# Turning a tile's softmax scales after its last value products, and three GpSimd products at other places

## The chip, the cores and the metric

One Trainium2 chip, the same program on all of its 8 cores. The metric is the device time of the slowest core, in microseconds. Engines are named as in the profile: PE is TensorE (PEld its weight loads), DVE VectorE, ACT ScalarE, POOL GpSimd, SP SyncE. Each engine runs its own queue in order and waits on semaphores.

## The reference

Tokens (4, 1024, 128) go through two layers; each layer adds an attention and a feed-forward branch to its input. The first layer, which the change touches, is a causal softmax attention with 8 heads of 64 and a gate per head:

```python
t = tokens * rsqrt(mean(tokens * tokens) + eps) * rms_w
gates = sigmoid(t @ w_gates)
q, k, v = t @ wq, t @ wk, t @ wv                        # per head
attn = softmax(where(causal, q @ k.T * scale, -max))
out = (attn @ v) * gates
pred_values = sum over heads of out @ wo
```

Its other branch is `r * (relu(k)**2 @ W_v)` with shifted tokens. The second layer is a gated delta-rule recurrence over the tokens behind a causal convolution of four taps, and a feed-forward branch whose weights are binarised: `bw = mean(abs(w)) * sign(w)`, used as `w + (bw - w)`.

## The kernel before

Two cores share one batch of 1024 tokens: each computes the keys and values of all of its rows and returns 512 rows. A core holds 8 tiles of 128 queries. The attention runs over 32 steps p, tile `p // 4`, pair of heads `p % 4`; a loop over slots p = 0 to 33, written in the same form on each engine, sets the order by hand. There is no scheduler: what stands in a slot's code is the order in the engine's queue. `extras(k)`, with k = 2p and 2p + 1, puts other work between the steps (the ffn branch, the second half of the projections, the turned binarised weights, the front of the second layer); the tables `QUAD`, `PROJECT_AT`, `BINARISED_AT` and `FRONT` say which k gets what.

A step goes through four engines. TensorE makes the scores of two heads (L1554, with a mask, L1561). VectorE takes the negated maxima (L2203). ScalarE makes the exponentials into Pbuf, with their sums into rs (L1005). TensorE turns Pbuf in blocks of 128 (L1537), first for head 0 (`turn_part(p, 0)`), a slot later for head 1. VectorE copies the first (L2070), ScalarE the second (L996), both to PT. TensorE then makes the value products (L1574, `weighted_values`) into bank 5. For p < 16 (tiles 0 to 3) scores are made a slot ahead; from p = 16 on they fill two banks a head, and are made in their own slot.

After a tile's fourth step come its scales. In the slot p = 4, 8, ... VectorE makes the reciprocal of the sums and spreads it times the gates into gsb, 128x512 (L2182, L2186, `gs_ready`). TensorE transposes gsb in four blocks into bank 6 (L1589, `turn_scales`, `R_turned`). ScalarE copies that to Rn (L1013, `copy_scales`, `R_ready`). VectorE multiplies bank 5 by Rn (L2195, `scaled_rows`, `OT_ready`). In the slot behind, TensorE multiplies by wo (L1605, `attention_out`), which for tile 0 also waits for VectorE's clamp of the ffn gates (L1725), and VectorE adds it to X (L2174).

Bank 6 serves much else, so its users wait for `R_ready`: the mixed product of the ffn (L1100) with the gates (L1064) behind it, k = 8; the hidden product, k = 19; the projection (L1139), k = 25; the turned weights (L1150), k = 33; control, k = 41; and tokens, k = 49.

GpSimd, in this order, makes the shift and squares of the ffn (L504, L505, L510), the products of the binarised weights in hT (L522 to L529, needed by TensorE at k = 33), the taps product (L534, needed by the second layer's convolution behind the attention), memsets, and then the front of the second layer, of which the first is the clearing of Px (L547), after the scores of p = 15.

Of the kernel before, what the change touches and what calls it, by code (L numbers as in the profile page):

```python
# [6 lines left out]
ALU = mybir.AluOpType  # L7
# [6 lines left out]
P = 128  # L14
# [8 lines left out]
def build(nc, A, out):  # L23
# [28 lines left out]
    with ExitStack() as ctx:  # L52
# [68 lines left out]
        def S(name):  # L121
            name = shared.get(name, (name,))[0]
            if name not in sems:
                sems[name] = ctx.enter_context(nc.semaphore(name))
            return sems[name]
# [232 lines left out]
        def last_of(p):  # L358
            return p // PAIRS - 1 if p and p % PAIRS == 0 else None
# [49 lines left out]
        def kk_bank(s, h):  # L409
            return 4 + h if s else 6  # L410


        QUAD = {"k0": 1, "relu0": 2, "er0": 3, "xn1": 4, "turn1": 5, "turned1": 6, "v2_0": 8, "fo0": 9, "eg1": 10, "values1": 12,
                "values1b": 14, "mixed1": 13, "sign": 14, "alpha": 14, "G1": 13, "ramp": 16, "k1": 19, "relu1": 20, "er1": 21,
                "v2_1": 22, "fo1": 23}

# [60 lines left out]
        def _(g):  # L477
# [40 lines left out]

            g.wait_ge(S("sign_ready"), 3)
            g.wait_ge(S("alpha_ready"), 2)  # L520
            for t in range(FT):
                g.tensor_tensor(w12s[:, 0, t * D:(t + 1) * D], w12s[:, 0, t * D:(t + 1) * D],  # L522
                                alpha[:, t:t + 1].to_broadcast([P, D]), ALU.mult)
# [5 lines left out]
            g.tensor_tensor(w12[:, :, :], w12[:, :, :], w12s[:, :, :], ALU.add).then_inc(S("bin_ready"), 1)  # L529


            g.wait_ge(S("taps_loaded"), 16)
            g.wait_ge(S("sign_ready"), 3)
            g.tensor_tensor(taps[:, :, :, :], taps[:, :, :, :],  # L534
                            w_in[:, :].rearrange("p (i d) -> p i d", i=3).unsqueeze(2).to_broadcast([P, 3, 4, D]), ALU.mult).then_inc(S("bin_step"), 1)
            g.memset(ones[:, :], 1.0)
            g.memset(qkv_in[:, :, :], 0.0)
            g.memset(Dc[:, :, :], 0.0)
# [6 lines left out]
            def clear(buffer, tiles):  # L545
                g.wait_ge(S("scores_done"), tiles * ROW)
                g.memset(buffer, 0.0).then_inc(S("back_zero"), 1)  # L547
# [15 lines left out]
            def front_conv(s):  # L563
                g.wait_ge(S("qkv2_ready"), count("qkv2_ready", s))
                for k in (2, 1, 0):
                    if k < 2:
                        g.wait_ge(S(f"conv2_{k + 1}"), count(f"conv2_{k + 1}", s))
                    tt(sq[:, 0, :, :].rearrange("p g t -> p (g t)"), qkv_in[:, 1, k:k + CH * P],
                       conv_w[:, 2, k:k + 1].to_broadcast([P, CH * P]), ALU.mult, f"conv2_m{k}")
                    g.wait_ge(S(f"conv2_m{k}"), count(f"conv2_m{k}", s))  # L570
                    tt(cy[:, 2, :, :], cy[:, 2, :, :], sq[:, 0, :, :], ALU.add, f"conv2_{k}")
# [93 lines left out]


            clear(Px, 4)
            front_conv(0)
            front_gates(0, 0)
            front_decays(0, 0)  # L670
# [18 lines left out]
        def _(act):  # L689
# [292 lines left out]
            def extras(k):  # L982
                quad_slot(k)
                if k in PROJECT_AT:
                    place_q(1, PROJECT_AT.index(k))
                if k in BINARISED_AT:
                    turn_binarised(BINARISED_AT.index(k))
                front_slot(k)
# [20 lines left out]
            def copy_scales(tile):  # L1009
                act.wait_ge(S("R_turned"), tile + 1)  # L1010
                if tile:
                    act.wait_ge(S("OT_ready"), tile)
                act.activation(Rn[:, :], bank(6), ACT.Copy).then_inc(S("R_ready"), 1)  # L1013


            for p in range(SLOTS):
                if p:
                    extras(2 * p - 1)
                if last_of(p) is not None and p < NP:
                    copy_scales(last_of(p))  # L1020
                if 1 <= p <= NP:
                    for part in range(parts(p - 1)):
                        copy_turned(p - 1, part)
                if p == NP:
                    copy_scales(last_of(p))
                if p < NP:
                    exponentials(p, 0)
                    exponentials(p, 1)
                extras(2 * p)
            extras(2 * SLOTS - 1)  # L1030

# [3 lines left out]
        def _(pe):  # L1035
# [585 lines left out]
            for p in range(SLOTS):  # L1621
                for those in scores_in(p):
                    scores(those)
                if last_of(p) is not None and p < NP:
                    turn_scales(last_of(p))
                if 1 <= p <= NP:
                    for part in range(parts(p - 1)):
                        turn_part(p - 1, 1, part)
                if p == NP:
                    turn_scales(last_of(p))  # L1630
                if p == NP + 1:
                    b_y(0, (0,))
                if out_of(p) is not None:
                    attention_out(out_of(p))
                extras(2 * p)
                if 1 <= p <= NP:
                    weighted_values(p - 1)
                if p < NP:
                    for part in range(parts(p)):
                        turn_part(p, 0, part)  # L1640
                extras(2 * p + 1)
# [730 lines left out]
```

## Time and profile before

| | us |
|---|---|
| median of 3 runs | 335.83 (335.63 to 336.03) |
| profiled execution, device time | 335.85 |
| its span, slowest core (core 0) | 334.1 |
| spans of the 8 cores | 330.2 to 334.1 |
| PE / DVE / ACT / POOL busy, core 0 | 270.1 / 207.4 / 135.3 / 68.3 |

The span runs from the first to the last instruction; the device time holds 1.75 us more. Busy times overlap, so they don't add up to the span. The granted clock is TensorE's; 1.00 in the rows is the upper of its two levels (2.4 GHz), 0.50 the lower (1.2 GHz).

### The profile page before, as it was taken

Reading aid. Unit: us, or ns where it says so; the run is one execution under the profiler, and the core shown is the slowest. Engines: PE = TensorE matmul, PEld = TensorE weight load, DVE = VectorE, ACT = ScalarE, POOL = GpSimd, SP = SyncE. Lnnn points to the kernel's source line nnn. Section 1 sums busy time; section 2 is a strip of 40 time slices with the busy share of each in tenths; the row PEclk is TensorE's granted clock in tenths of the full one; section 3 lists DMA queues with packets and bytes.
Section 4 is the critical chain, followed back from the end, with each engine's and each line's share of the span. In section 5 each row is a group of like instructions: output and inputs, shape, how many; then the busy total and the mean of one; then the engine's idle time right before and its main releaser. Section 6 shows DMA issues by size and latency. Waiting matters only on the chain.

```text
span 334.1 us, 6607 instructions; the slowest of 8 cores (330.2 to 334.1 us)
## 1 busy us (share of the span) xinstructions
PE 270.1 (81%) x2597; PEld 189.8 (57%) x2597; DVE 207.4 (62%) x478; ACT 135.3 (40%) x315; POOL 68.3 (20%) x70
## 2 busy tenths in 40 slices
PE   0398779979589889999899999976975897598873
PEld 0244465446355566577567766666763365597761
DVE  2625544673735367497955589996674688673455
ACT  1223431524333546649544544472153338025101
POOL 2200120000980100093503000040042107510000
PEclk9999975969859999999999999997998599799855
DMA  4880000000000000000000000000000000000001
GB/s 117 186 194 1 2 1 0 2 0 0 2 0 0 2 0 4 0 2 2 0 2 3 3 2 1 2 0 2 0 0 4 2 1 0 2 0 4 2 2 32
DMA packets 9566, 4.84 MB, mean 14 GB/s; under 512 B 5184, under 2 KB 9152, under 8 KB 9536
## 3 DMA queue, kind: packets, MB, share of 16 engines
q1 hardware_dynamic: 9536, 4.42, 5.6%
q8 instruction: 21, 0.34, 0.5%
q14 instruction: 9, 0.07, 0.1%
HBM read 4.15 MB, written 0.26 MB: 13 GB/s over the span
## 4 chain that ended last, share of the span: by engine, by line
PE 60%; DVE 22%; ACT 9%; issue 5%; DMA 2%; POOL 1%; SPq 0%; ACTq 0%; DVEq 0%
PE ps_all L1554 8%; PE ps_all L1574 8%; PE ps_all L1537 7%; PE ps_all L1305 6%; PE ps_all L1139 5%; PE ps_all L1192 4%; PE ps_all L1605 3%; DVE nb L2203 3%; PE ps_all L1379 2%; ACT Pbuf L1005 2%; ACT PT L996 2%; DVE terms L2088 2%; DVE gsb L2186 2%; PE ps_all L1091 2%; DMA X<-in_L_attn_tokens_dram 2%
## 5 line engine op out<-in xcount | busy, mean ns | idle before, releaser
L2203 DVE TENSOR_REDUCE nb<-ps_all 128x1 f32<-128x128 f32 (+7 forms) x64 | 45.4, 751 | 21.2 <-PE ps_all L1561 21.0
L1574 PE MATMUL ps_all<-PT,V 128*64 128x128 f32 x576 | 40.4, 286 | 10.2 <-ACT PT L996 9.9
L1537 PE MATMUL ps_all<-ident,Pbuf 128*128 128x128 f32 x288 | 46.7, 291 | 2.2 <-ACT Pbuf L1005 1.4
L2070 DVE COPY PT<-ps_all 128x384 f32<-128x384 f32 (+3 forms) x48 | 25.3, 554 | 36.4 <-PE ps_all L1537 36.2
L1005 ACT ACTIVATE Pbuf<-ps_all,nb 128x128 f32<-128x128 f32 (+7 forms) x64 | 46.9, 743 | 1.8 <-DVE nb L2203 1.7
L996 ACT ACTIVATE PT<-ps_all 128x384 f32<-128x384 f32 (+3 forms) x48 | 21.9, 488 | 59.3 <-PE ps_all L1537 59.2
L1574 PEld LDWEIGHTS ps_all<-PT,V 128*64 128x64 f32 x576 | 32.5, 141 | 18.1 <-issue 17.3
L1554 PE MATMUL ps_all<-K,Qp 64*128 64x512 f32 (+3 forms) x192 | 41.4, 537 | 0.1
L1537 PEld LDWEIGHTS ps_all<-ident,Pbuf 128*128 128x128 f32 x288 | 32.6, 146 | 9.3 <-issue 5.0
L1554 PEld LDWEIGHTS ps_all<-K,Qp 64*128 64x128 f32 x192 | 16.5, 193 | 15.4 <-issue 14.4
L1379 PEld LDWEIGHTS ps_all<-St,Qp 128*128 128x128 f32 x62 | 13.0, 244 | 11.5 <-DVE St L2009 7.8
L1192 PE MATMUL ps_all<-x1T_last,taps 128*128 128x512 f32 x24 | 15.3, 748 | 1.6 <-DVE Lc L1945 0.9
L1379 PE MATMUL ps_all<-St,Qp 128*128 128x32 f32 x62 | 13.5, 304 | 2.3 <-DVE St L2009 2.3
L2088 DVE TENSOR_TENSOR terms<-Tt,Lt 128x2 f32<-128x2 f32 (+14 forms) x30 | 14.7, 491 | 0.4
L510 POOL TENSOR_TENSOR ce<-cy 128x512 f32<-128x512 f32 x2 | 2.1, 1039 | 57.0 <-ACT cy L716 57.0
L2009 DVE TENSOR_TENSOR St<-ps_all,Bc 128x32 f32<-128x32 f32 x31 | 5.9, 190 | 12.5 <-PE ps_all L1379 11.8
L1013 ACT ACTIVATE Rn<-ps_all 128x512 f32<-128x512 f32 x8 | 4.8, 598 | 21.4 <-PE ps_all L1589 21.3
L1005 ACT ACTIVATION_READ_ACCUMULATOR Pbuf<-ps_all,nb 128x1 f32 x64 | 13.3, 208 | 0.0
L2062 DVE COPY K<-ps_all 128x512 f32<-128x512 f32 x8 | 5.5, 692 | 12.2 <-PE ps_all L1139 12.2
L1561 PEld LDWEIGHTS ps_all<-causal,identb 128*128 128x128 bf16 x64 | 3.7, 98 | 15.8 <-issue 15.3
L781 ACT ACTIVATE ce<-ce 128x512 f32<-128x512 f32 x15 | 9.5, 631 | 7.8 <-DVE ce L1868 7.4
L1605 PE MATMUL ps_all<-wo_sb,xT_OT 128*128 128x128 f32 x64 | 11.1, 331 | 0.7 <-DVE eg L1725 0.7
(260 smaller groups left out, 476.5 us busy)
## 6 DMA issues: line engine op xcount, KB each, us to landing
taps<-taps_dram SPq DMA_DIRECT2D x1, 768.0 KB, 5.6
X<-in_L_attn_tokens_dram SPq DMA_DIRECT2D x2, 256.0 KB, 4.2
hT<-in_L_ffn_w_dram SPq DMA_DIRECT2D x2, 256.0 KB, 6.1
kqT<-in_L_attn_wv_dram SPq DMA_DIRECT2D x1, 256.0 KB, 4.3
wq_sb<-in_L_attn_wq_dram SPq DMA_DIRECT2D x1, 256.0 KB, 5.1
wk_sb<-in_L_attn_wk_dram SPq DMA_DIRECT2D x1, 256.0 KB, 6.4
wo_sb<-in_L_attn_wo_dram SPq DMA_DIRECT2D x1, 256.0 KB, 6.9
Tt<-unit_dram SPq DMA_DIRECT2D x1, 256.0 KB, 5.6
```

What stands on the lines that cost most here:

```text
L996: act.activation(turned_weights(p, 1)[:, first * P:last * P], turn_bank(part)[:, 0:(last - first) * P], ACT.Copy).then_inc(S("PTb_copied"), 1)
L1005: act.activation(weights_of(p, hh)[:, 0:W], heads_banks(p, hh)[:, 0:W], ACT.Exp, bias=nb[:, u:u + 1], accum_out=rs[:, u:u + 1]).then_inc(S ...
L1192: ins = pe.matmul(bank(qkv_bank(1, i)), taps[:, i, k, :], x1T_last[:, k:k + CH * P], start=(k == 0), stop=(k == 3))
L1305: return pe.matmul(bank(at)[:, c:c + m], lhs[:, i, :], flat[:, i * n:i * n + m], start=True, stop=True)
L1379: pe.matmul(state_bank(s), Ax[:, n % NB, n // NB, :], St[:, state_before(s, n), :], start=True, stop=True).then_inc(S(f"AS{n}_done"), 1)
L1537: ins = pe.transpose(turn_bank(part)[:, (j - first) * P:(j - first + 1) * P], weights_of(p, hh)[:, j * P:(j + 1) * P], ident[:, :])
L1554: pe.matmul(heads_banks(p, hh)[:, c * 512:c * 512 + w], Qp[r, tile, pair, :], K[r, pair, c * 512:c * 512 + w], start=True, stop=False)
L1574: ins = pe.matmul(bank(5)[64 * hh:64 * hh + 64, pair * P:(pair + 1) * P], V[:, j, (2 * pair + hh) * E:(2 * pair + hh + 1) * E], turned_wei ...
L1605: ins = pe.matmul(out_bank(tile)[:, 0:P], OT[:, pair * P:(pair + 1) * P], wo_sb[:, pair, :], start=(pair == 0), stop=(pair == PAIRS - 1))
L2070: v.tensor_copy(turned_weights(p, 0)[:, first * P:last * P], turn_bank(part)[:, 0:(last - first) * P]).then_inc(S("PTa_copied"), 1)
L2088: v.tensor_tensor(part, Tt[:, 0:i, :, 0:i].rearrange("p c b j -> p b c j"), Lt[:, 0:i, :, i].rearrange("p j b -> p b j").unsqueeze(2).to_b ...
L2203: v.tensor_reduce(nb[:, u:u + 1], heads_banks(p, hh)[:, 0:W], AX.X, ALU.max, negate=True).then_inc(S("max_ready"), 1)
```

## The change

In all tiles but the last, `turn_scales` on TensorE moves from ahead of `turn_part(p - 1, 1)` to behind `weighted_values(p - 1)`; `copy_scales` on ScalarE moves from ahead of the copy of the turned weights to behind the two exponentials of p. `v2_0` goes from 8 to 9, so that tile 0's mixed product and gates stand behind the moved transposes and not ahead of them. On GpSimd the weight products wait in addition for the third `gs_ready`, and the taps product goes behind the clearing of Px. VectorE's order is the same.

```diff
-        QUAD = {... "v2_0": 8, "fo0": 9, ...
+        QUAD = {... "v2_0": 9, "fo0": 9, ...
...
             g.wait_ge(S("sign_ready"), 3)
             g.wait_ge(S("alpha_ready"), 2)
+            g.wait_ge(S("gs_ready"), 3)
             for t in range(FT):
...
-            g.wait_ge(S("taps_loaded"), 16)
-            g.wait_ge(S("sign_ready"), 3)
-            g.tensor_tensor(taps[:, :, :, :], taps[:, :, :, :],
-                            w_in[:, :].rearrange("p (i d) -> p i d", i=3).unsqueeze(2).to_broadcast([P, 3, 4, D]), ALU.mult).then_inc(S("bin_step"), 1)
             g.memset(ones[:, :], 1.0)
...
             clear(Px, 4)
+            g.wait_ge(S("taps_loaded"), 16)
+            g.tensor_tensor(taps[:, :, :, :], taps[:, :, :, :],
+                            w_in[:, :].rearrange("p (i d) -> p i d", i=3).unsqueeze(2).to_broadcast([P, 3, 4, D]), ALU.mult).then_inc(S("bin_step"), 1)
             front_conv(0)
```

On ScalarE:

```diff
-                if last_of(p) is not None and p < NP:
-                    copy_scales(last_of(p))
                 if 1 <= p <= NP:
...
                     exponentials(p, 1)
+                if last_of(p) is not None and p < NP:
+                    copy_scales(last_of(p))
                 extras(2 * p)
```

On TensorE:

```diff
-                if last_of(p) is not None and p < NP:
-                    turn_scales(last_of(p))
                 if 1 <= p <= NP:
...
                     weighted_values(p - 1)
+                if last_of(p) is not None and p < NP:
+                    turn_scales(last_of(p))
                 if p < NP:
```

TensorE in slot 4 (tile 0's scales), from the scores of p = 5 to those of p = 6. Pbuf are the exponentials, PT the turned ones, gsb the scales; L1100 is the mixed product, L1064 the gates. Before:

```order
39 L1561 MATMUL ps_all<-causal,identb 128x128 x2
40 L1589 MATMUL ps_all<-ident,gsb 128x128 x4
41 L1537 MATMUL ps_all<-ident,Pbuf 128x128
42 L1100 MATMUL ps_all<-qk_n,ce 128x128 x4
43 L1064 MATMUL ps_all<-wg_sb,TT 128x8 x4
44 L1574 MATMUL ps_all<-PT,V 64x128 x2
45 L1537 MATMUL ps_all<-ident,Pbuf 128x128 x2
46 L1554 MATMUL ps_all<-K,Qp 128x256 x2
```

And what moves there:

```order
-L1589 MATMUL ps_all<-ident,gsb 128x128 x4
-L1537 MATMUL ps_all<-ident,Pbuf 128x128
+L1537 MATMUL ps_all<-ident,Pbuf 128x128
+L1574 MATMUL ps_all<-PT,V 64x128 x2
+L1589 MATMUL ps_all<-ident,gsb 128x128 x4
+L1537 MATMUL ps_all<-ident,Pbuf 128x128 x2
 L1100 MATMUL ps_all<-qk_n,ce 128x128 x4
 L1064 MATMUL ps_all<-wg_sb,TT 128x8 x4
-L1574 MATMUL ps_all<-PT,V 64x128 x2
-L1537 MATMUL ps_all<-ident,Pbuf 128x128 x2
 L1554 MATMUL ps_all<-K,Qp 128x256 x2
```

The scales now stand behind the value products, and the mixed product and the gates behind the turned weights of p = 4.

TensorE in slot 12 (tile 2's scales), from the scores of p = 13 to the projection:

```order
 L1561 MATMUL ps_all<-causal,identb 128x128 x2
-L1589 MATMUL ps_all<-ident,gsb 128x128 x4
 L1537 MATMUL ps_all<-ident,Pbuf 128x128 x3
 L1574 MATMUL ps_all<-PT,V 64x128 x6
+L1589 MATMUL ps_all<-ident,gsb 128x128 x4
 L1537 MATMUL ps_all<-ident,Pbuf 128x128 x4
 L1139 MATMUL ps_all<-TT,wq_sb 128x512
```

The transposes moved past three turned blocks of p = 11 and its value products. Slots 8, 16, 20, 24 and 28 change in this way too.

ScalarE in the same slot:

```order
-L1013 ACTIVATE Rn<-ps_all 128x512
 L996 ACTIVATE PT<-ps_all 128x384
 L1005 ACTIVATE Pbuf,rs<-ps_all,nb 128x512 x2
+L1013 ACTIVATE Rn<-ps_all 128x512
 L770 ACTIVATE Qp<-ps_all 128x4x128
```

The copy of the scales moved past the copy of the turned weights and two exponentials.

## Rows read from the trace of the kernel before

**Rows 1.** The page's chain by engine, and the cores view.

```profile
PE 60%; DVE 22%; ACT 9%; issue 5%; DMA 2%; POOL 1%; SPq 0%; ACTq 0%; DVEq 0%
...
core 0: 334.1 us, clock 0.900
...
core 6: 333.5 us, clock 0.901
```

**Rows 2.** Who waited for whom, TensorE, 40 to 230 us: total, times, longest.

```profile
PE ps_all L1589 <- DVE gsb L2186: 7.4, 3, 4.4
```

**Rows 3.** Timeline of core 3, tile 0's boundary: start, us, engine, line, operation.

```profile
44.39 0.66 PE L1589 MATMUL ps_all<-ident,gsb 128*128 128x128 f32 x4 [1.30 <-DVE gsb L2186]
...
45.82 1.13 PE L1100 MATMUL ps_all<-qk_n,ce 128*128 128x128 f32 x8 [0.67 <-ACT Rn L1013]
...
47.68 0.44 PE L1574 MATMUL ps_all<-PT,V 128*64 128x128 f32 x4
...
48.41 0.70 PE L1554 MATMUL ps_all<-K,Qp 64*128 64x256 f32 x4
...
51.09 1.50 PE L1605 MATMUL ps_all<-wo_sb,xT_OT 128*128 128x128 f32 x8 [1.52 <-DVE eg L1725]
```

**Rows 4.** Timeline of core 1, tile 1's boundary.

```profile
64.03 0.28 PE L1561 MATMUL ps_all<-causal,identb 128*128 128x128 bf16 x2
...
66.03 0.66 PE L1589 MATMUL ps_all<-ident,gsb 128*128 128x128 f32 x4 [1.71 <-DVE gsb L2186]
...
67.73 0.66 PE L1574 MATMUL ps_all<-PT,V 128*64 128x128 f32 x8 [0.83 <-ACT PT L996]
...
68.80 0.92 PE L1554 MATMUL ps_all<-K,Qp 64*128 64x384 f32 x4
```

**Rows 5.** Timeline of core 0, tile 2's boundary.

```profile
87.74 0.28 PE L1561 MATMUL ps_all<-causal,identb 128*128 128x128 bf16 x2
88.22 1.38 DVE L1738 TENSOR_TENSOR X<-X,sq 128x512 f32<-128x512 f32 x1
89.13 2.67 POOL L529 TENSOR_TENSOR hT<-hT 128x1024 f32<-128x1024 f32 x1
...
89.75 2.60 DVE L2186 TENSOR_TENSOR gsb<-rinv,G 128x512 f32<-128x512 f32 x1
91.76 3.88 POOL L534 TENSOR_TENSOR taps<-taps,w_in 128x1536 f32<-128x1536 f32 x1
...
92.40 1.11 PE L1589 MATMUL ps_all<-ident,gsb 128*128 128x128 f32 x4 [4.37 <-DVE gsb L2186]
```

**Rows 6.** Timeline of core 0, tile 4's boundary: its value products.

```profile
144.28 1.31 PE L1574 MATMUL ps_all<-PT,V 128*64 128x128 f32 x20 [0.61 <-ACT PT L996]
```

**Rows 7.** Timelines of cores 0, 3, 1 and 6: transposes of scales.

```profile
44.92 0.71 PE L1589 MATMUL ps_all<-ident,gsb 128*128 128x128 f32 x4 [1.30 <-DVE gsb L2186]
...
68.73 0.66 PE L1589 MATMUL ps_all<-ident,gsb 128*128 128x128 f32 x4 [1.70 <-DVE gsb L2186]
...
65.20 0.97 PE L1589 MATMUL ps_all<-ident,gsb 128*128 128x128 f32 x4 [1.70 <-DVE gsb L2186]
...
87.36 1.11 PE L1589 MATMUL ps_all<-ident,gsb 128*128 128x128 f32 x4 [4.37 <-DVE gsb L2186]
...
45.80 1.11 PE L1589 MATMUL ps_all<-ident,gsb 128*128 128x128 f32 x4 [1.30 <-DVE gsb L2186]
...
90.77 1.11 PE L1589 MATMUL ps_all<-ident,gsb 128*128 128x128 f32 x4 [4.38 <-DVE gsb L2186]
...
116.19 0.66 PE L1589 MATMUL ps_all<-ident,gsb 128*128 128x128 f32 x4
```

**Rows 8.** One stretch of core 0: PE, PEld, DVE, ACT, POOL busy, then granted clock.

```profile
89.90:100.00 10.10, 6.87 (x27) 4.45 (x27) 4.93 (x5) 3.02 (x7) 9.05 (x7) 0.50 0.00 0
```

**Rows 9.** Timeline of core 0: the clearing of Px, and tile 3's gsb.

```profile
107.89 1.80 POOL L547 MEMSET Qp<- 128x2048 f32 x1 [8.94 <-PE ps_all L1561]
...
117.97 0.69 DVE L2186 TENSOR_TENSOR gsb<-rinv,G 128x512 f32<-128x512 f32 x1
```

More of the change, by code:

```diff
@@ L410, in kk_bank @@
             return 4 + h if s else 6
-        QUAD = {"k0": 1, "relu0": 2, "er0": 3, "xn1": 4, "turn1": 5, "turned1": 6, "v2_0": 8, "fo0": 9, "eg1": 10, "values1": 12,
+        QUAD = {"k0": 1, "relu0": 2, "er0": 3, "xn1": 4, "turn1": 5, "turned1": 6, "v2_0": 9, "fo0": 9, "eg1": 10, "values1": 12,
                 "values1b": 14, "mixed1": 13, "sign": 14, "alpha": 14, "G1": 13, "ramp": 16, "k1": 19, "relu1": 20, "er1": 21,
```

## The prediction

> **What bounds the kernel now.** I read the page first, for the chain that ended last: TensorE holds 60% of it, VectorE 22% [rows 1]. So the change is worth what it takes from TensorE's waits or from work at TensorE's lower clock. Next came the cores view, in the same group: core 0 is slowest at 334.1 us, core 6 has 333.5, both with a mean granted clock of 0.90, so the clock is lost somewhere on each. Then the view of who waited for whom, for TensorE over the attention [rows 2]: 7.4 us in three waits for gsb, the table of scales. These waits are as long on the other cores where rows below show them. Last the timeline at those three places, on the core that was at full clock there [rows 3 to 5].
>
> In the third place [rows 5] the reader is to see VectorE, not TensorE: the scores end at 88.02 (87.74 + 0.28) and the transposes start at 92.40. In between VectorE spends 1.38 on an addition and 2.60 on gsb, while GpSimd runs weight products. The same gsb takes 0.69 with GpSimd idle [rows 9].
>
> At the four later boundaries (tiles 3 to 6) TensorE does not wait for gsb at all: three waits are in [rows 2], so the others are nil, since the long scores give VectorE time.
>
> **The change, part by part: the stalls.**
>
> *Tile 0 (slot 4), core 3 [rows 3].* Before, TensorE waits 1.30 for gsb, then 0.67 for the copy of the scales, then does the mixed product and the gates, the values (47.68), the next turned weights, and the scores at 48.41. Afterwards the values of pair 3 and the turned weights of pair 4 stand ahead of the mixed product. The values run while gsb is made, the turned weights while ScalarE copies the scales. ScalarE's two exponentials, which now stand ahead of this copy, wait for nothing new: they begin when it would have idled. So the mixed product starts where it does now (45.82; gsb sets that) and the scores follow it 48.41 - 47.68 = 0.73 earlier. Behind them attention_out waits 1.52 for VectorE's clamp of the gates, because VectorE does the turned weights of pair 4, the scaled rows and two ffn operations after TensorE has come to them. With the turned weights done before the mixed product, I put all of this under TensorE's scores: 1.52 goes. Sum 2.25; I take 2.0, since the 1.52 is fully gone only if VectorE keeps up. Bounds: 0.7 (the wait stays) and 2.6.
>
> *Tile 1 (slot 8), core 1 [rows 4].* Scores end 64.31, next scores start 68.80: 4.49 us. Afterwards the two turned weights start about 0.3 after those scores, when VectorE has emptied their bank; with them, ScalarE's copy and the handing over between engines (1.1 together, an estimate: the 1.70 from the start of L1589 to that of the values, less 0.6 for the copy of the scales) the values start at 65.7, take 0.66 and end at 66.4. gsb was ready at 66.0, when L1589 started, so nothing is waited for. The four transposes hold 0.5 and the three turned weights behind them again 0.5 (an estimate, at that rate a block), and the next scores start near 67.3: 1.5 saved. Bounds: 0.8 and 1.7 (the whole wait).
>
> *Tile 2 (slot 12), core 0 [rows 5].* The moved products leave VectorE its addition at 0.69 and gsb at 0.69: gsb is ready 0.7 + 1.9 = 2.6 earlier, near 89.8. TensorE meanwhile turns weights, waits for ScalarE's copy and does twelve value products: an estimate of 2.2 us by tile 1's (1.1 + 0.66 for eight products, half as many again here and one transpose more). It reaches the scales at 90.2 and waits for nothing. All 4.37 goes. The projection behind it waits for the copy of the scales (R_ready 3), now behind two exponentials: I charge 0.1. Term: 4.3. Bounds: 2.6 (only VectorE's gain passes through) and 5.0.
>
> *Tiles 3 to 6.* The same 0.6 us of transposes is on TensorE's path on either side of the values. What can be gained is that ScalarE copies the turned weights before the scales; the value products wait 0.61 for that copy [rows 6]. I take 0.3 for the four together; bounds 0 and 4 x 0.6 = 2.4. The last tile is unchanged.
>
> *GpSimd.* The products cost nothing where they go, if the cover holds. The weight products start behind the third gsb and have until slot 16, some 25 us in today's trace, for no more than 8 us of work (an estimate: three times the longest, 2.67 [rows 5]). VectorE's work of slots 12 to 15 reads PSUM (maxima, copies), not two SBUF tables. The taps product (3.88) now follows the clearing of Px, which ended at 109.69; it would end by 113.6, and the fourth gsb starts at 117.97 [rows 9], 4.4 us later. Both are released by the scores, so the distance shifts with them.
> Here a rule of the Trainium skill is weighed. Row first: gsb started at 89.75, while a weight product ran from 89.13 to 91.80, and ended at 92.35, 0.55 after it. The Trainium skill (SBUF — State Buffer, Who interferes with whom) says that a VectorE instruction with two SBUF inputs and a GpSimd instruction that reads SBUF exclude each other: the later one is blocked until the first ends. With that rule this trace agrees within 0.15 us (91.80 + 0.69 = 92.49 against 92.35).
>
> Sum of the stalls: 2.0 + 1.5 + 4.3 + 0.3 = 8.1 us (bounds 4.1 to 11.7).
>
> **The clock.** All cores run the same program, so the cores price a fall [rows 3, 4, 5, 7]. From tile 0's scales to tile 1's: 23.81 on core 0, at half clock from about 45.5 to 59, and 20.81 on core 3, mostly at full clock: a fall costs 3.0. From tile 1's to tile 2's: 23.67 on core 0 (fallen about 69.6 to 77) and 21.33 on core 1 (not fallen; core 6 the same within 0.1): 2.3. From tile 2's to tile 3's [rows 7, 8] it took 25.42 on core 6, and all cores fell; core 0's stretch at half clock holds 6.87 us of TensorE work, so at most half of it, 3.4, can be had. I take 2.4 on core 6.
> The second and third falls follow the waits for gsb of 1.7 and 4.4 us, and I expect them gone with the waits. The first was there before tile 0's scales on four cores, core 6 among them (its four transposes take 1.11 instead of 0.66 [rows 7]), so it stays on most cores, and the slowest is one of them.
>
> **The sum.** By core: core 0 334.1 - 8.1 - 2.3 - 3.0 = 320.7 (its third fall at 3.0); core 6, which has no second fall to give back, 333.5 - 8.1 - 2.4 = 323.0. Core 6 would be slowest. The profiled execution took 335.85 for a span of 334.1, so 1.75 lies around it: 323.0 + 1.75 = 324.75. It stands 0.02 above the median of the runs, 335.83. Forecast **324.7**.
>
> **The rivals.**
> - *The clock falls stay.* The new order still has short TensorE gaps (the copies between turned weights and values, about 0.6 each). Then only the stalls go: 335.83 - 8.1 = 327.7. For it: fall 1 came on some cores without a gsb wait. Against: they are a third of the waits that preceded the other falls.
> - *All three falls go*: core 6 would be at 324.7 - 3.0 = 321.7.
> - *The wait moves.* The scales are copied after two exponentials, and VectorE stands at scaled_rows until that copy, with the next maxima queued behind it; TensorE's mixed product, projection, turned weights of the ffn, control and token products wait for R_ready too. If half of the 8.1 comes back so and the falls stay: 331.8. Against: ScalarE does its exponentials earlier by the time for which it now stands waiting for the transposes, which is no less than TensorE's own wait for gsb.
> - *Slower.* The same mechanism in full: each of seven tiles holds VectorE, and with it the maxima and exponentials of the next pair, by d. It decides from 7 d > 8.1, d = 1.2 us, twice the copy's 0.6. At d = 1.5: 335.8 - 8.1 + 10.5 = 338. Against: in slot 12 copy_turned and the R copy would end within 0.3 us of each other.
> - *A product lands on a gsb.* By the Trainium skill's rule above (SBUF — State Buffer, Who interferes with whom) a gsb behind the start of the taps product would be blocked to its end. In this kernel's rows that is at most 3.88 + TensorE's wait on it: 324.7 + 3.9 = 328.6. It needs the 4.4 us of distance gone.
> - *No effect*: the waits are TensorE's, which holds the chain, so this needs a stall as long somewhere else; 335.8.
>
> **How the numbers follow.** Forecast 0.48 (its own range 322.5 to 326.3); clock falls stay 0.17; all falls go 0.12; wait moves 0.10; a product lands on a gsb 0.04; no effect 0.04; slower 0.05. A measurement of this kernel tells about 0.2% (0.7 us) from no change. The range reaches from 320.0 (all falls gone, and more of the tiles' bounds) to 329.5 (falls stay, some of the stalls back) and leaves out the moved wait, no effect, slower and a little below: 0.2. Faster 0.91, same 0.04, slower 0.05.
>
> **What would show each step.** Right: no TensorE wait for gsb over 0.3 us in tiles 0 to 2 (except tile 0's, cut to about 0.3); gsb of tile 2 at 0.69; attention_out of tile 0 with no wait for the clamp; distances between the scales transposes of tiles 1 and 2 of about 21 us and between 2 and 3 of about 21 to 22 on all cores; granted clock 1.00 from 65 us to 215. Wrong: VectorE idle before scaled_rows with the copy of scales as releaser, TensorE waiting for Rn before the projection or the mixed product by over 0.5, gsb of 2 us or more in any tile, or a clock still at 0.5 beyond 60 us.

## The result and the profile after

The changed kernel takes 320.37 us (median of 4 runs, 317.06 to 321.94), the kernel before 335.76 on the same chip (4 runs, 335.63 to 336.03): ratio 0.9508, 95% interval 0.9427 to 0.9588. The forecast was 324.7 with a range of 320.0 to 329.5. The median stands just inside its low end; by the ratio the change gives 335.83 x 0.9508 = 319.3, under it. The ratios leave out two slow executions, the last of these four (321.94, in which core 2 alone had a mean clock of 0.915) and one of shift_later below (340.85, with 0.82 to 0.88 on the four cores of one die); with all four runs of the changed kernel the medians give 0.954.

The cores view of the profiled execution (321.41 us), a core a row:

```profile
core 0: 313.1 us, clock 0.938
...
core 4: 318.4 us, clock 0.936
...
core 6: 319.6 us, clock 0.926
```

Before, the slowest core had clock 0.900 [rows 1]; now core 6 is alone at 0.926. The page's chain by engine, after: the share of TensorE has risen from 60% to 64%, since what went were waits.

```profile
PE 64%; DVE 21%; ACT 7%; issue 5%; DMA 1%; POOL 1%; SPq 0%; ACTq 0%; DVEq 0%
```

Who waited for whom, TensorE on core 6, 40 to 215 us (total, times, longest), beside [rows 2]:

```profile
PE ps_all L1574 <- ACT PT L996: 8.4, 14, 0.8
...
PE ps_all L1100 <- ACT Rn L1013: 0.4, 1, 0.4
PE ps_all L1139 <- ACT Rn L1013: 0.2, 1, 0.2
...
PE ps_all L1589 <- DVE gsb L2186: 0.2, 1, 0.2
```

The 7.4 us for gsb are 0.2. What is left is the value products' wait for ScalarE's copy of the turned weights, 0.6 a step, which was there before [rows 6].

Timeline of core 6, tile 0's boundary, beside [rows 3]:

```profile
41.84 1.04 POOL L504 TENSOR_TENSOR ce<-xT_OT,mu 128x512 f32<-128x512 f32 x1 [5.17 <-ACT xT_OT L706]
41.87 1.55 DVE L2186 TENSOR_TENSOR gsb<-rinv,G 128x512 f32<-128x512 f32 x1
...
43.48 1.11 PE L1589 MATMUL ps_all<-ident,gsb 128*128 128x128 f32 x4 [0.23 <-DVE gsb L2186]
44.63 0.60 ACT L1013 ACTIVATE Rn<-ps_all 128x512 f32<-128x512 f32 x1 [1.05 <-PE ps_all L1589]
...
45.37 2.05 PE L1100 MATMUL ps_all<-qk_n,ce 128*128 128x128 f32 x8 [0.35 <-ACT Rn L1013]
...
50.63 1.70 PE L1605 MATMUL ps_all<-wo_sb,xT_OT 128*128 128x128 f32 x7
```

attention_out (L1605) no longer waits for the clamp. But this core has its clock fallen: the transposes take 1.11. The same boundary on core 0, which has not:

```profile
42.60 0.66 PE L1589 MATMUL ps_all<-ident,gsb 128*128 128x128 f32 x4 [0.22 <-DVE gsb L2186]
...
44.03 1.13 PE L1100 MATMUL ps_all<-qk_n,ce 128*128 128x128 f32 x8 [0.56 <-ACT Rn L1013]
45.88 0.70 PE L1554 MATMUL ps_all<-K,Qp 64*128 64x256 f32 x4
...
46.87 1.14 PE L1605 MATMUL ps_all<-wo_sb,xT_OT 128*128 128x128 f32 x8
```

Tile 2's boundary on core 6, beside [rows 5]. The addition and gsb take 0.69 each, GpSimd's weight products begin behind gsb, TensorE finds gsb ready within 0.2 us and waits 0.25 for Rn; its longest wait there is that of the value products for ScalarE's copy, 0.73:

```profile
80.54 0.69 DVE L1738 TENSOR_TENSOR X<-X,sq 128x512 f32<-128x512 f32 x1
...
81.38 0.69 DVE L2186 TENSOR_TENSOR gsb<-rinv,G 128x512 f32<-128x512 f32 x1
...
81.41 0.88 PE L1574 MATMUL ps_all<-PT,V 128*64 128x128 f32 x12 [0.73 <-ACT PT L996]
...
82.22 0.66 PE L1589 MATMUL ps_all<-ident,gsb 128*128 128x128 f32 x4
82.24 1.47 POOL L523 TENSOR_TENSOR hT<-hT,alpha 128x128 f32<-128x128 f32 x4 [5.73 <-DVE gsb L2186]
...
83.56 1.13 PE L1139 MATMUL ps_all<-TT,wq_sb 128*128 128x512 f32 x2 [0.25 <-ACT Rn L1013]
```

The clock of core 6 and of core 0 by stretches (PE, PEld, DVE, ACT, POOL busy, then granted clock):

```profile
40.00:50.00 10.00, 8.38 (x43) 6.24 (x42) 6.60 (x13) 3.34 (x13) 2.48 (x2) 0.67 0.00 1
50.00:60.00 10.00, 10.00 (x57) 6.28 (x56) 4.65 (x11) 4.40 (x18) 0.00 (x0) 0.82 0.00 0
60.00:70.00 10.00, 8.72 (x68) 5.25 (x67) 8.89 (x22) 5.88 (x17) 0.00 (x0) 1.00 0.01 2
...
90.00:100.00 10.00, 8.32 (x60) 4.74 (x59) 3.95 (x6) 5.06 (x12) 8.09 (x6) 1.00 0.00 0
```

```profile
40.00:50.00 10.00, 8.70 (x73) 6.32 (x70) 7.69 (x17) 4.31 (x17) 2.48 (x2) 1.00 0.00 1
50.00:60.00 10.00, 9.02 (x55) 4.25 (x54) 7.65 (x19) 6.30 (x21) 0.00 (x0) 1.00 0.00 0
```

The best measure of a tile is the time from its reciprocal (L2182, once a tile) to the next tile's. The first two on core 6, then on core 0 (after):

```profile
41.64 0.19 DVE L2182 RECIPROCAL rinv<-rs 128x8 f32<-128x8 f32 x1
...
63.51 0.19 DVE L2182 RECIPROCAL rinv<-rs 128x8 f32<-128x8 f32 x1
```

```profile
40.77 0.19 DVE L2182 RECIPROCAL rinv<-rs 128x8 f32<-128x8 f32 x1
...
58.48 0.19 DVE L2182 RECIPROCAL rinv<-rs 128x8 f32<-128x8 f32 x1
```

21.87 and 17.71. All of them (us; "fallen" means that the clock fell in the interval on that core):

| tiles | before | after |
|---|---|---|
| 0 to 1 | 24.0 to 24.7 on seven cores, 21.68 on core 3 | 17.71 on seven, 21.87 on core 6 |
| 1 to 2 | 21.77 fallen (0, 2, 3, 5, 7), 19.43 not (1, 4, 6) | 17.64 |
| 2 to 3 | 28.23 (0, 7), 27.88 (2, 3, 5), 27.3 (1, 4, 6) | 21.64 |
| 3 to 4 | 22.00 | 22.31 |
| 4 to 5 | 26.20 | 25.30 |
| 5 to 6, 6 to 7 | 28.15, 28.15 | 28.23, 28.15 |

From the first reciprocal to the last: core 6 175.75 before, 165.13 after; core 0 179.16 and 160.96. Ahead of the first the mean over the cores went from 42.5 to 42.3, behind the last from 112.8 to 111.7.

### The profile page after: what moved, and what is told of

Read it like the earlier page. It is cut to its first block, busy times and chain, and to the rows that moved or that the text cites. A ratio compares the mean times of both kernels' runs of the same rounds, so it can differ in the third digit from the quotient of the medians.

```text
span 319.6 us, 6606 instructions; the slowest of 8 cores (312.2 to 319.6 us)
## 1 busy us (share of the span) xinstructions
PE 264.1 (83%) x2597; PEld 187.0 (59%) x2597; DVE 203.3 (64%) x478; ACT 135.7 (42%) x315; POOL 67.6 (21%) x70
## 4 chain that ended last, share of the span: by engine, by line
PE 64%; DVE 21%; ACT 7%; issue 5%; DMA 1%; POOL 1%; SPq 0%; ACTq 0%; DVEq 0%
PE ps_all L1554 9%; PE ps_all L1574 8%; PE ps_all L1537 7%; PE ps_all L1305 7%; PE ps_all L1139 5%; PE ps_all L1192 4%; PE ps_all L1605 3%; DVE nb L2203 3%; PE ps_all L1379 2%; DVE terms L2088 2%; ACT PT L996 2%; PE ps_all L1091 2%; PE ps_all L1561 2%; PE ps_all L1589 1%; DVE PT L2070 1%
## 5 line engine op out<-in xcount | busy, mean ns | idle before, releaser
L2203 DVE TENSOR_REDUCE nb<-ps_all 128x1 f32<-128x128 f32 (+7 forms) x64 | 45.3, 750 | 21.9 <-PE ps_all L1561 21.7
L1005 ACT ACTIVATE Pbuf<-ps_all,nb 128x128 f32<-128x128 f32 (+7 forms) x64 | 46.8, 742 | 1.7 <-DVE nb L2203 1.7
L1574 PE MATMUL ps_all<-PT,V 128*64 128x128 f32 x576 | 39.0, 279 | 9.6 <-ACT PT L996 9.3
L1537 PE MATMUL ps_all<-ident,Pbuf 128*128 128x128 f32 x288 | 44.3, 281 | 2.8 <-ACT Pbuf L1005 1.4
L1574 PEld LDWEIGHTS ps_all<-PT,V 128*64 128x64 f32 x576 | 31.6, 138 | 17.3 <-issue 16.5
L1554 PE MATMUL ps_all<-K,Qp 64*128 64x512 f32 (+3 forms) x192 | 40.2, 523 | 0.1
L1537 PEld LDWEIGHTS ps_all<-ident,Pbuf 128*128 128x128 f32 x288 | 31.5, 142 | 8.5 <-issue 5.0
L1554 PEld LDWEIGHTS ps_all<-K,Qp 64*128 64x128 f32 x192 | 16.1, 188 | 14.4 <-issue 13.4
L1305 PE MATMUL ps_all<-Zc,Bx 128*128 128x128 f32 (+3 forms) x64 | 8.3, 291 | 2.9 <-DVE Zc L2109 2.9
L1139 PE MATMUL ps_all<-TT,wq_sb 128*128 128x512 f32 x16 | 9.6, 682 | 1.1 <-DVE TT L1709 0.8
```

What stands on the lines that cost most here:

```text
L1005: act.activation(weights_of(p, hh)[:, 0:W], heads_banks(p, hh)[:, 0:W], ACT.Exp, bias=nb[:, u:u + 1], accum_out=rs[:, u:u + 1]).then_inc(S ...
L1139: pe.matmul(bank(at + c), weights[:, 2 * pair:2 * pair + 2, :].rearrange("p h e -> p (h e)"), TT[:, half * HALF:(half + 1) * HALF], start= ...
L1305: return pe.matmul(bank(at)[:, c:c + m], lhs[:, i, :], flat[:, i * n:i * n + m], start=True, stop=True)
L1537: ins = pe.transpose(turn_bank(part)[:, (j - first) * P:(j - first + 1) * P], weights_of(p, hh)[:, j * P:(j + 1) * P], ident[:, :])
L1554: pe.matmul(heads_banks(p, hh)[:, c * 512:c * 512 + w], Qp[r, tile, pair, :], K[r, pair, c * 512:c * 512 + w], start=True, stop=False)
L1574: ins = pe.matmul(bank(5)[64 * hh:64 * hh + 64, pair * P:(pair + 1) * P], V[:, j, (2 * pair + hh) * E:(2 * pair + hh + 1) * E], turned_wei ...
```

## The experiments

My theory after this result: (a) the waits for gsb and what GpSimd adds to them went, by two separate edits; (b) the clock falls hung on these waits, the first too; (c) the spread of the changed kernel is whether a core of a run still falls at tile 0. The rivals: one edit carries all; the clock follows nothing in the kernel's order and its share came from elsewhere; the spread is the start of the run.

**late_only**: the changed kernel with GpSimd's code of before.

```diff
-            g.wait_ge(S("gs_ready"), 3)
             for t in range(FT):
...
+            g.wait_ge(S("taps_loaded"), 16)
+            g.tensor_tensor(taps[:, :, :, :], taps[:, :, :, :],
...
             g.memset(ones[:, :], 1.0)
...
             clear(Px, 4)
-            g.wait_ge(S("taps_loaded"), 16)
-            g.tensor_tensor(taps[:, :, :, :], taps[:, :, :, :],
```

> The scales turned late on TensorE and ScalarE as in the change; GpSimd's products stay where they were. Theory: the third gsb still takes 2.6 us beside a weight product, TensorE reaches it 2.2 us after its scores and so waits about 2.1 us for it; against the changed kernel the stretch from the second to the fourth reciprocal (39.3 us there) is about 2.8 us longer (0.7 for the addition, 2.1 for the wait), and there may be a clock fall on top. Time 323 to 326. Rival, that GpSimd's moves carry nothing because TensorE's other work covers gsb: the stretch stays within 0.5 us of 39.3, time 319 to 321.

Measured 321.73 (320.83 to 322.59), ratio 0.9571 (0.953 to 0.9612). Intervals on all cores: 17.71, 18.34, 24.6 to 24.9, then as in the changed kernel. Core 0 at tile 2 (lines one lower than before):

```profile
76.73 1.38 DVE L1737 TENSOR_TENSOR X<-X,sq 128x512 f32<-128x512 f32 x1
77.63 2.67 POOL L529 TENSOR_TENSOR hT<-hT 128x1024 f32<-128x1024 f32 x1
78.25 2.60 DVE L2185 TENSOR_TENSOR gsb<-rinv,G 128x512 f32<-128x512 f32 x1
...
80.91 1.12 PE L1588 MATMUL ps_all<-ident,gsb 128*128 128x128 f32 x4 [2.44 <-DVE gsb L2185]
```

The 1.38 and 2.60 are those of before. The late turning alone takes 4.37 down to 2.44, and the transposes at 1.12 show the clock fallen behind it. GpSimd's part is worth 43.0 - 39.28 = 3.7 us over tiles 1 and 2, once the other edit is in. I had expected 2.8 and, on top of it, perhaps a fall; the fall came, on all eight cores. The time is still under the expected 323 to 326; in the profiled execution no core fell at tile 0 (17.71 on all).

**gpsimd_only**: the kernel before with GpSimd's code of the changed one.

```diff
+            g.wait_ge(S("gs_ready"), 3)
             for t in range(FT):
...
-            g.wait_ge(S("taps_loaded"), 16)
-            g.wait_ge(S("sign_ready"), 3)
-            g.tensor_tensor(taps[:, :, :, :], taps[:, :, :, :],
...
             clear(Px, 4)
+            g.wait_ge(S("taps_loaded"), 16)
+            g.tensor_tensor(taps[:, :, :, :], taps[:, :, :, :],
```

> GpSimd's products moved as in the change; TensorE and ScalarE in the old order. Theory: addition and third gsb at 0.69 each, so TensorE's third wait falls from 4.4 to about 1.8 us, the first two stay (1.3, 1.7); if the clock still falls behind each wait, 335.8 - 2.6 = 333; if the third fall goes too, about 330.5. Rival, that the moves only shift the clash to another VectorE operation: some gsb or addition at twice its 0.69, time 335 or more.

Measured 330.82 (330.27 to 331.35), ratio 0.9842 (0.9803 to 0.9881). Waits of TensorE on core 0:

```profile
PE ps_all L1589 <- DVE gsb L2186: 4.8, 3, 1.8
```

The third wait is now 1.8 instead of 4.4, and on four cores nothing falls behind it: 2 to 3 is 23.21 there, 24.65 to 25.98 on those that fall. Alone the two edits give 5.3 (0.0158 x 335.8) and 14.4 (0.0429 x 335.8), together 16.5 (0.0492 x 335.8; 16.9 by the narrower ratio of after_again): the sum is about 3 too high. Both shorten the same third wait, from 4.4 to 1.8 by the one and to 2.4 by the other.

**before_filled**: the kernel before with throw-away products (128x128, bf16) where TensorE waits for the first three gsb. No result is touched; each wait ends where it did, but TensorE is busy for a part of it.

```diff
+                fill(bank(6)[:, 0:P], (9, 13, 36, 0, 0, 0, 0, 0)[tile])
                 pe.wait_ge(S("gs_ready"), tile + 1)
```

> The kernel before, with throw-away 128x128 bf16 products (9, 13 and 36 of them) into free bank 6 ahead of the three waits for gsb, whose results nothing reads; order and waits are as before. It parts the clock from the stalls. Theory: the waits stay, the falls behind them go: the granted clock stays at its upper level from tile 0's scales on for most cores, and the time falls by what the falls cost the slowest core, 5 to 8 us: 328 to 331. Rival, that the falls are not caused by these waits: clock and time as before, 335.8, or more by the filling.

Measured 330.78 (330.69 to 330.95), ratio 0.9841 (0.9805 to 0.9878). 0 to 1 is 21.6 to 21.7 on seven cores (24.67 before), 1 to 2 19.43 on all, 2 to 3 25.12 on core 0, 26.75 on six and 27.88 on core 3. The eighth core of the first interval is core 3, with 23.05. Core 0, 38 to 60, 60 to 80 and 80 to 100 us:

```profile
38.00:60.00 22.00, 18.24 (x121) 11.51 (x122) 11.84 (x29) 8.11 (x32) 2.48 (x2) 0.92 0.01 2
60.00:80.00 20.00, 17.44 (x146) 11.29 (x145) 13.19 (x29) 10.29 (x32) 3.31 (x6) 1.00 0.00 1
80.00:100.00 20.00, 16.14 (x134) 10.00 (x134) 13.07 (x18) 7.70 (x19) 14.02 (x10) 1.00 0.00 1
```

Core 1 behind the first wait and at the third, and what is left idle of the third wait:

```profile
44.00:49.00 5.00, 3.75 (x30) 2.84 (x30) 2.07 (x4) 2.10 (x9) 0.00 (x0) 1.00 0.01 2
49.00:54.00 5.00, 4.61 (x27) 3.39 (x28) 2.14 (x8) 0.73 (x4) 0.00 (x0) 0.66 0.00 0
80.00:90.00 10.00, 6.97 (x65) 5.30 (x64) 6.89 (x8) 2.32 (x6) 9.92 (x8) 0.85 0.00 0
...
84.88 0.66 PE L1595 MATMUL ps_all<-ident,gsb 128*128 128x128 f32 x4 [1.97 <-DVE gsb L2192]
```

The filling cuts TensorE's idle time to 0.80, 0.98 and 1.97 us at the three waits (1.30, 1.70 and 4.37 before). At tiles 0 and 1 no core falls any more. What is left of falls: on all eight cores one of 3 to 4 us (7 on core 3) from about 49 to 51 us, at the wait of 1.52 for the clamp, which core 3 had in the kernel before; and on seven cores one as short behind the 1.97 that the third wait still leaves idle. So the first and second falls do hang on TensorE standing idle for gsb, which is shown: with less of the wait idle and its end where it was, the clock stays up and the kernel gains 5.3 us. For the third it is shown on core 0 alone; on the others the fall became shorter.

**tile0_early**: the changed kernel with tile 0's scales turned in the old order.

```diff
-        QUAD = {... "v2_0": 9, "fo0": 9, ...
+        QUAD = {... "v2_0": 8, "fo0": 9, ...
+        EARLY = (0,)
...
+                if p and last_of(p) in EARLY:
+                    turn_scales(last_of(p))
```

The two lines stand ahead of `turn_part(p - 1, 1)`; `copy_scales` on ScalarE is moved back in the same way.

> The changed kernel, with tile 0 alone in the old order (scales turned first, mixed product at k = 8). It prices tile 0's step. Theory: from the first to the second reciprocal 21.7 to 24.7 us instead of 17.7, as in the kernel before, so 4 us at least with the fall of the clock in most executions; the later intervals are as in the changed kernel (17.6, 21.6). Time 323 to 326. By the prediction's term for tile 0 (2.0 us, with the first fall left on the slowest core either way) it would be 320.4 + 2.0 = 322.4.

Measured 324.31 (323.68 to 324.78), ratio 0.9653 (0.9609 to 0.9697). 0 to 1 is 24.5 to 24.7 on four cores, 21.7 to 23.0 on the others, and all later intervals as after. Tile 0's step is worth 3.9 us of the slowest core by the medians, 324.3 against 320.4, and 4.9 by the ratios ((0.9653 - 0.9508) x 335.8), which are a chip apart; my term for it was 2.0, with the clock fall left in.

**after_filled**: the changed kernel with a few throw-away products around tile 0, in waits of half a microsecond.

```diff
                 for part in range(parts(p)):
+                    if p < 4:
+                        fill(bank(5)[:, 384:512], 4)
                     pe.wait_ge(S("PTa_copied"), parts_before(p) + part + 1)
...
+                fill(bank(6)[:, 0:P], (3, 0, 0, 0, 0, 0, 0, 0)[tile])
                 pe.wait_ge(S("gs_ready"), tile + 1)
...
                 if i == 0:
+                    fill(bank(0)[:, 0:P], 5)
                     pe.wait_ge(S("R_ready"), 1)
```

> The changed kernel with throw-away 128x128 bf16 products in TensorE's short waits of slots 1 to 5 (four ahead of each of the first four value groups, three ahead of the first scales, five ahead of the mixed product), nothing else moved. Theory: what spreads the changed kernel's times (317.1 to 321.9) is whether a core falls at tile 0, worth 4.2 us; with the waits filled no core falls, every core takes 17.7 us from the first to the second reciprocal, and the time is 316 to 318 in each execution. Rival, that the spread comes from elsewhere (the loads, the part behind the attention): the spread stays and the median is within 1 us of 320.4.

Measured 316.79 (316.72 to 317.52), ratio 0.9427 (0.9401 to 0.9453); 0 to 1 is 17.65 on every core and the spread is 0.8 us, not 4 to 5. So (c) holds as far as a filled wait can show it; but see wide_early, which had four runs without a whole fall and has no filling.

**after_again**: nothing changed, more runs.

> The changed kernel once more, with nothing edited, beside the two kernels below on one chip. The fall at tile 0 varies from run to run: 317 to 322 us as before, each run's time set by whether its slowest core has the fall (interval 0 to 1 of 21.9 on such a core, 17.7 on the others), every other interval as before (17.64, 21.64, 22.31, 25.30, 28.23, 28.15). A value outside 317 to 322, or a spread below 1 us, would speak against that reading.

Measured 319.27 (317.58 to 322.02, 6 runs), ratio 0.9498 (0.946 to 0.9537). The profiled execution took 317.58, and none of its cores fell: 17.71 on all eight. Its core 6, 40 to 50 us:

```profile
40.00:50.00 10.00, 7.92 (x62) 5.59 (x62) 7.59 (x18) 3.53 (x14) 2.48 (x2) 1.00 0.01 2
```

The mean clock of each run's slowest core sorts the six runs: 0.939 in those of 317.58 and 317.82 us; 0.927, 0.927, 0.928 and 0.926 in those of 319.26, 319.27, 320.84 and 322.02. 0.926 is what core 6 had, above, with the fall. So the time of a run is set, as far as mean clocks tell (only one of the six has a trace), by whether one of the cores falls at tile 0. How far above 319 it comes also depends on which core it is: first reciprocals stand at 40.8 to 44.9 us, core by core.

**taps_old_place**: the changed kernel with the taps product right behind the weight products.

```diff
+            g.tensor_tensor(taps[:, :, :, :], taps[:, :, :, :],
...
             g.memset(ones[:, :], 1.0)
...
             clear(Px, 4)
-            g.tensor_tensor(taps[:, :, :, :], taps[:, :, :, :],
```

> The changed kernel with the taps product back at its old place, right behind the weight products, which still wait for the third gsb. Theory: GpSimd's part of the gain lies in the weight products alone, since no VectorE work with two SBUF inputs stands in slots 12 to 15: all intervals as in the changed kernel within 0.05 us (21.64 behind tile 2). Rival, that the taps product had to move too: some VectorE instruction behind the third gsb is lengthened and the interval grows by 1 us or more.

Measured 320.58 (318.58 to 321.84), ratio 0.9529 (0.9482 to 0.9576), intervals 1 to 7 as after. The move of the taps product carries nothing; what GpSimd's part gives is the wait of the weight products.

**shift_later**: the changed kernel; GpSimd's second shift of the ffn (L504, L505) waits for the first gsb, beside which it ran.

```diff
                 if ahead:
+                    g.wait_ge(S("gs_ready"), 1)
                     shift(i + 1, 1 - qd)
```

> The changed kernel, with GpSimd's second shift of the ffn held until the first gsb is made. Theory: two inputs from SBUF on VectorE clash with a GpSimd product that reads SBUF, so the first gsb falls from 1.55 to 0.69 us; TensorE then waits for nothing there and tile 0's interval shrinks by 0.2 to 0.3 (17.7 to 17.4 or 17.5). Rival: gsb's 1.55 has another cause and stays. The time of the whole can't tell them apart (0.1%).

Measured 317.16 (median of all four; 316.01 to 317.64 without the 340.85), ratio 0.9422 (0.9386 to 0.9457). Core 0:

```profile
44.20 0.69 DVE L2187 TENSOR_TENSOR gsb<-rinv,G 128x512 f32<-128x512 f32 x1
44.97 1.04 POOL L504 TENSOR_TENSOR ce<-xT_OT,mu 128x512 f32<-128x512 f32 x1 [7.07 <-DVE gsb L2187]
```

gsb takes 0.69 instead of 1.55, 0 to 1 is 17.42, and no core of the profiled execution fell: 17.41 to 17.43 on all eight.

**wide_early**: the changed kernel with tiles 3, 5 and 6 in the old order (`EARLY = (3, 5, 6)` in the edit of tile0_early, `v2_0` at 9).

> The changed kernel with the scales of tiles 3, 5 and 6 in the old order; tiles 0, 1, 2 and 4 turned late. Theory: late turning pays only where TensorE stood at gsb; the intervals behind tiles 3, 5 and 6 return to 22.00, 28.15 and 28.15 from 22.31, 28.23 and 28.15, tile 4's stays 25.3 (26.2 before): 0.4 us less in all. Rival, that tile 4's gain of 0.9 hangs on the late turning of tile 3: it goes back to 26.2.

Measured 316.38 (315.35 to 318.28), ratio 0.9416 (0.9367 to 0.9465). 3 to 4 is 22.00, 5 to 6 28.13; tile 4, still late, keeps 25.30. The intervals of these three tiles give 0.4; that the median is 4 below 320.4 comes from tile 0, where in the profiled execution no core had a whole fall (17.71 on seven, 18.93 on core 1). Nothing in the edit touches tile 0. Nor is chance a good account: of the 14 runs of the changed kernel, after_again and taps_old_place ten have a slowest core at 0.915 to 0.928, while the four here have 0.935 to 0.942; at 4 in 14 that would come once in over a hundred times (an estimate from these counts). Why this kernel doesn't fall there is open.

**best_unfilled**: wide_early and shift_later together.

> Scales of tiles 3, 5 and 6 turned early, and GpSimd's second shift behind the first tile's scales, nothing else. If the two gains are independent the intervals are 17.4, 17.64, 21.64, 22.0, 25.3, 28.1, 28.1 on all cores: 0.3 + 0.3 + 0.2 = 0.8 below a run of the changed kernel that has no fall, so 316.0 (315.5 to 316.6), with a small spread if the later shift is what keeps the clock up at tile 0 (the wait ahead of the scales is 0.8 shorter). Rival: the fall at tile 0 depends on the start of the run and not on that wait: then one core in some runs still has 21 there, and the times spread to 320.

Measured 317.05 (316.14 to 317.63), ratio 0.9424 (0.94 to 0.9447). The intervals are as expected: 17.42, 17.64, 21.63, 22.00, 25.30, 28.13, 28.15 on all cores. The time is 1.0 above the expected 316.0 and outside the range that I gave. The step from the intervals was sound and its base was not: I had subtracted the 0.8 from the run without a fall of the first four (317.06), and on this chip such runs of the changed kernel take 317.58 and 317.82, which gives 316.9. The spread is 1.5 us, against 4.4 of the changed kernel beside it, and the lowest mean clock of a slowest core is 0.933, so by this sign no core that set the time had a whole fall at tile 0. That the later shift does this is not shown: shift_later without the early turning had none in three runs, but wide_early without the later shift had none in four. What the shift shortens is gsb, by 0.86; TensorE's wait for it was only 0.22.

**best**: the same with the filling.

> The kernel without the filling, and the throw-away products of the filled kernel with it. If the later shift alone keeps the clock at tile 0, both give the same, 316.0 (315.5 to 316.6). If it doesn't, this one is the lower by 1 to 3 us in the median and its spread is under 1 us. The throw-away products themselves are not to lengthen any interval (17.65 against 17.71 in the filled kernel).

Measured 316.47 (315.84 to 317.14), ratio 0.9408 (0.9384 to 0.9432), intervals 17.48, 17.64, 21.63, 22.07, 25.30, 28.13, 28.14. The intervals of the two overlap: in this kernel the filling adds nothing that can be measured, and costs 0.06 in two places. No kernel here beats these by more than its uncertainty; against the changed kernel on the same chip (0.9498, 0.946 to 0.9537) they are 0.8 and 0.9% lower.

## Why the prediction missed

*The sum on a fallen core* came out at its size. On core 6 of the profiled execution the seven intervals went from 175.75 to 165.13: 10.6 us, where my terms for it, stalls 8.1 and third fall 2.4, gave 10.5. The terms one by one, predicted and measured: tile 0 2.0 and 2.6; tile 1 1.5 and 1.1; tile 2 4.3 and 4.2; the third fall 2.4 and 2.2; tiles 3 to 6 0.3 and 0.5. That the sums agree within 0.1 is luck, as the misses cancel. Its span fell by 13.9; 2.3 more stand ahead of the first reciprocal (43.97 to 41.64) and 1.0 behind the last, neither in the sum. The 2.3 are at least in part chance: in the trace before this core was at half clock from about 31 to 35 us, ahead of anything that the change moves, and in that after it was not. Those parts differ by 2 to 4 us between the cores of one execution, and over the eight cores their means went down by 0.2 and 1.1; what takes the 1.1 is open.

*The step that failed* is that the first fall "stays on most cores, and the slowest is one of them", which priced it at nothing. I read it as standing ahead of the scales, since the transposes of core 6 take 1.11 [rows 7]. The trace of the kernel before says otherwise. Core 6, whose wait for gsb lasts from 44.50 to 45.80:

```profile
44.00:45.00 1.00, 0.50 (x6) 0.11 (x2) 0.97 (x3) 0.09 (x1) 0.84 (x1) 1.00 0.00 0
45.00:46.00 1.00, 0.20 (x1) 0.20 (x2) 1.00 (x2) 0.00 (x0) 1.00 (x2) 0.67 0.00 0
```

The clock fell inside the wait, at about 45.3, on cores 1 and 5 too, and on cores 0, 2 and 7 in the transposes right behind it. Only core 4 had lost it earlier, at about 37.8. So the argument for "the clock falls stay", that fall 1 came on some cores without this wait, held for one core. before_filled shows that the fall hangs on the wait. With the wait gone it is on one core of eight in the trace after, and on none in that of after_again; what makes a single core still fall, with no wait over 0.52 us in the 5 us ahead of it, is open.

The second half of the sentence held more often than not: by the mean clocks the slowest core was a fallen one in three of the four runs. What "most cores" does is to let the fall hit a core that is late already. An estimate from the trace after: core 4, not fallen, took 318.4; with the 4.2 us of a fall it would take 322.6, and 322.6 + 1.75 = 324.4 is nearly the forecast of 324.7. Measured were 321.41 in that execution, where the one fallen core is the slowest, and 317.06 in the run where, by the mean clocks, none did. Of the rivals "all three falls go" (321.7, which I gave 0.12) names what happened on most cores.

*The price of the first fall* was mis-sized: 3.0 by core 3 as an unfallen one. But core 3 lost its clock too, from about 51.8 to 55.2 us, behind its 1.52 us wait for the clamp. From two cores of the same trace after it is 21.87 - 17.71 = 4.2.

*Tile 0's stall* was 2.0, and measures 2.6 between fallen cores (24.48 to 21.87) and 4.0 between core 3 before and an unfallen one after (21.68 to 17.71), the latter with core 3's fall of 51.8 to 55.2 us in it. On unfallen cores its argument came out: counted from the reciprocal the mixed product starts where it did (3.27 on core 3 before, 3.26 on core 0 after), the scores 0.75 earlier (0.73 predicted) and attention_out 2.4 earlier (2.25). But the 1.52 was read on core 3 and the sum was made for core 6, which waited 0.70 for the clamp:

```profile
55.10 2.07 PE L1605 MATMUL ps_all<-wo_sb,xT_OT 128*128 128x128 f32 x8 [0.70 <-DVE eg L1725]
```

There attention_out came 2.1 earlier, and the clock was back sooner. The mixed product waits for Rn, 0.56 on core 0, over the 0.5 I had named as a sign of trouble; it had waited 0.67 on core 3 before, so nothing follows from it.

*Tile 1*: 1.5 predicted. Its interval went from 19.43 to 17.64 on unfallen cores, but 0.7 of these 1.8 us is VectorE's addition ahead of tile 2's reciprocal, at 0.69 instead of 1.38: late_only, without it, has 18.34. So tile 1's term is 1.1. *Tile 2*: core 0 of before_filled, unfallen with the wait's end as before, has 25.12, so the stall is 25.12 - 21.64 = 3.5, and 4.2 with the addition's 0.7; the third fall is 27.33 - 25.12 = 2.2 on core 6 and 28.23 - 25.12 = 3.1 on core 0 (2.4 and 3.0 predicted). *Tiles 1 and 2 with their falls*: core 6 46.8 - 39.3 = 7.5 (predicted 1.5 + 4.3 + 2.4 = 8.2), core 0 50.0 - 39.3 = 10.7 (predicted 11.1). The second and third falls went, as predicted.

*Tiles 3 to 6*: 0.3 predicted, 0.5 measured, and made otherwise: tile 3 loses 0.31, tile 4 gains 0.90, tile 5 loses 0.08. wide_early shows that the tiles are independent of each other in this; what tile 4 gains by was not tried.

*GpSimd at no cost in its new places*: right. The weight products end at 89.6, the taps product (94.70 to 98.14 on core 6) ends 4.9 us ahead of the fourth gsb (103.01, at 0.69); the rival of a product on a gsb did not occur. The rule I weighed, of the Trainium skill (SBUF — State Buffer, Who interferes with whom), was borne out by the runs: moved off GpSimd's products gsb takes 0.69 at tile 2 (2.60 in late_only) and 0.69 at tile 0 in shift_later (1.55 beside L504). It held at tile 0 as well, and there I didn't apply it: gsb had that delay before too (1.55 on core 6).

*The moved wait* and *slower*: neither occurred; the longest waits for Rn are 0.2 to 0.6.

## What to carry to other kernels

Price a stall of TensorE twice, as the wait and as the clock that it takes away behind it, and take the price of a fall from a core whose clock you have looked up over the whole interval. A fall that shows on all cores but one is not a property of the start: look for the wait it follows on each, and if it's one that the change removes, let it go in the forecast too. Where cores of one program fall or not by chance, the slowest core decides the time, and the spread of the runs tells how many are at risk.

## What the runs showed of the hardware beyond that

- A clock fall in this stage, where TensorE often waits for the other engines, costs 2.3 us (21.77 - 19.43, about 7 us at half clock) to 4.2 us (21.87 - 17.71, about 10 us at half clock). It can come on one core alone, while the seven others run the same program without it.
- Throw-away products in the waits alone gave the kernel before 5.3 us (ratio 0.9841), and with a few in waits of about 0.5 us the changed kernel's time was even (0.8 us of spread instead of 4.4 to 4.9).
- GpSimd pays as well for a clash with VectorE: L505, beside gsb, took 1.48, and 1.04 when it was moved off; a weight product took 2.67 and then 2.36, the taps product 3.88 and then 3.44.

```profile
42.83 1.48 POOL L505 TENSOR_TENSOR ce<-xT_OT,mu 128x512 f32<-128x512 f32 x1
...
87.21 2.36 POOL L530 TENSOR_TENSOR hT<-hT 128x1024 f32<-128x1024 f32 x1
...
94.70 3.44 POOL L666 TENSOR_TENSOR taps<-taps,w_in 128x1536 f32<-128x1536 f32 x1
```
